# A fused quantised feed-forward and window-attention pass: rounding split in two, a new order of the turn's steps, and one product moved to GpSimd

## The edit

The rounding is split into `fp4_steps` (scaling and the grid steps) and `fp4_sums` (the two additions that form the levels). For the hidden values the second piece now comes after the attention's turn, sum and copy; the norm of the tokens comes after that too. The last product of the hidden values (levels by signed scales, into `hq`) is computed on GpSimd, with a new semaphore `leveled` before it; the vector engine's token rounding waits for that product before it writes the shared buffers. TensorE runs the down products before the transposes of `xq`, and the scalar engine takes absolute values and signs of the tokens after the band and the value copies.

```diff
-def fp4_rounds(nc, dve, xabs, nb, b):
+def fp4_steps(nc, dve, xabs, nb, b):
     ...
     nc.vector.tensor_scalar(up, up, WHOLES, WHOLES, ALU.add, ALU.subtract)
     nc.vector.tensor_scalar(ab, ab, 4.0, PAIRS_OF, ALU.max, ALU.add)
     dve.drain()
+
+
+def fp4_sums(nc, dve, nb, b):
+
+    ab, lev, up = b["ab"][:, 0:nb, :], b["lev"][:, 0:nb, :], b["up"][:, 0:nb, :]
     nc.vector.scalar_tensor_tensor(out=lev, in0=lev, scalar=HALVES, in1=up, op0=ALU.subtract, op1=ALU.add)
     dve.drain()
     nc.vector.scalar_tensor_tensor(out=lev, in0=ab, scalar=PAIRS_OF + 6.0, in1=lev, op0=ALU.subtract, op1=ALU.add)
...
 # TensorE
+                if has(even - 1, NCH):
+                    downs(even - 1)
                 if has(even, NCH):
                     turn_x(even)
-                if has(even - 1, NCH):
-                    downs(even - 1)
...
 # scalar engine
+                if one:
+                    make_band(t - 1)
+                if now:
+                    v_copies(t)
                 if has(even, NCH):
                     signs_of_x(even)
...
-                if one:
-                    make_band(t - 1)
-                if now:
-                    v_copies(t)
...
 # GpSimd
+            def quantise_hidden(c):
+                pool.wait_ge(leveled, upto(c))
+                pool.wait_ge(hq_ps, upto(c - 1, CT))
+                pool.drain()
+                nc.gpsimd.tensor_tensor(out=blocks(hq[:, :, :]), in0=buf["lev"][:, :, :],
+                                        in1=sg[:, :, :], op=ALU.mult).then_inc(hq_sb, 1)
...
                     bias(t)
+                if has(even - 1, NCH):
+                    quantise_hidden(even - 1)
                 if has(even, NCH):
                     signed(even, signs_x, scale_x, signed_x, sgx, CT * NBX)
...
 # vector engine
                 dve.wait_ge(absed_x, upto(c))
-                fp4_rounds(nc, dve, axx[:, :, :], CT * NBX, buf)
+                dve.wait_ge(hq_sb, upto(c - 1))
+                fp4_steps(nc, dve, axx[:, :, :], CT * NBX, buf)
+                fp4_sums(nc, dve, CT * NBX, buf)
...
             def round_hidden(c):
                 dve.wait_ge(absed_h, upto(c))
-                fp4_rounds(nc, dve, ax[:, :, :], CT * NBH, buf)
+                fp4_steps(nc, dve, ax[:, :, :], CT * NBH, buf)
 
             def quantise_hidden(c):
+                fp4_sums(nc, dve, CT * NBH, buf)
                 dve.wait_ge(signed_h, upto(c))
-                dve.wait_ge(hq_ps, upto(c - 1, CT))
-                nc.vector.tensor_tensor(out=blocks(hq[:, :, :]), in0=buf["lev"][:, :, :],
-                                        in1=sg[:, :, :], op=ALU.mult).then_inc(hq_sb, 1)
-                dve.drain()
+                dve.drain().then_inc(leveled, 1)
...
-                if has(even - 1, NCH):
-                    quantise_hidden(even - 1)
-                if has(even, NCH):
-                    tokens_norm(even)
                 if has(odd - 1, NCH):
                     rows_norm(odd - 1)
                 if one:
...
                 if has(t + 1, NT):
                     x_copy(t + 1)
+                if has(even - 1, NCH):
+                    quantise_hidden(even - 1)
+                if has(even, NCH):
+                    tokens_norm(even)
                 if has(even, NCH):
                     quantise_tokens(even)
```

More of the change, by code:

```diff
@@ L1057, in fp4_levels @@
     absed()
-    fp4_rounds(nc, dve, xabs, nb, b)
+    fp4_steps(nc, dve, xabs, nb, b)
+    fp4_sums(nc, dve, nb, b)
 def quantised_window_pass(nc, X, E, fp4, w, const, first, later):
@@ L1091, in quantised_window_pass @@
         scale_h, signs_h, signed_h, hq_sb = (kf.sem(n) for n in ("scale_h", "signs_h", "signed_h", "hq_sb"))
+        leveled = kf.sem("leveled")
         xq_ps, xq_T = kf.sem("xq_ps"), kf.sem("xq_T")
```

## The computation

```python
def fp4_quant_dequant(x):              # blocks of 16 along the last dim
    xb = x.reshape(shape[:-1] + (shape[-1] // BLOCK, BLOCK))
    scale = jnp.maximum(jnp.max(jnp.abs(xb), axis=-1, keepdims=True) / 6.0, 1e-12)
    xn = xb / scale
    idx = jnp.searchsorted(_MID, jnp.abs(xn))
    return (_GRID[idx] * jnp.sign(xn) * scale).reshape(shape)   # grid 0 .5 1 1.5 2 3 4 6
...
gate = fp4_linear(x, w_gate)           # x: 2048 x 128 per sequence, weights 352 x 128
y = fp4_linear(x, w_up)
h = jax.nn.silu(gate) * y
return fp4_linear(h, w_down)
...
x = x + _L0_attn_ref(_layernorm(x, axis=-1), ...)
x = x + _L0_ffn_ref(_layernorm(x, axis=-1), ...)
x = x + _L1_attn_ref(_layernorm(x, axis=-1), ...)   # begins with _mha over windows of 32
x = x + _L1_ffn_ref(_layernorm(x, axis=-1), ...)
```

## Where the time went without the edit

| | |
|---|---|
| median of 3 runs | 1850.68 us (1847.11 to 1971.58) |
| profiled execution | 1847.38 us |
| span of its slowest core (core 1) | 1845.6 us |
| spans of the 8 cores | 1833.2 to 1845.6 us |
| fused block, by the products on `hq` | first at 722.7 us, last at 939.5 us, 8 of them |
| busy, whole span | PE 1611.9, DVE 1409.9, ACT 1428.0, POOL 590.5 us |
| 835.00 to 852.50 us (an even turn, 17.5 us) | PE 14.10, DVE 15.09, ACT 9.10, POOL 5.16 us, granted clock 0.90 |
| 852.50 to 865.20 us (the odd turn behind it, 12.7 us) | PE 11.92, DVE 9.06, ACT 12.19, POOL 2.73 us, granted clock 1.00 |

### One profiled run, no edit

One profiled execution on the slowest core, in us unless ns is written; L12 is line 12 of the kernel. 1 busy time (PEld: TensorE's weight loads), 2 busy tenths in 40 slices (PEclk: granted clock), 3 DMA queues, 4 the chain that ended last, 5 costly groups with the idle time before them and its releaser, 6 DMA issues. The chain is left out here.

```text
span 1845.6 us, 53767 instructions; the slowest of 8 cores (1833.2 to 1845.6 us)
## 1 busy us (share of the span) xinstructions
PE 1611.9 (87%) x22173; PEld 1007.2 (55%) x22173; DVE 1409.9 (76%) x2270; ACT 1428.0 (77%) x2655; POOL 590.5 (32%) x844
## 2 busy tenths in 40 slices
PE   4699999999999984798896599747999999999996
PEld 2233333333333333576775478634777777777775
DVE  6799999999999965777653545437888887888872
ACT  3499999999999984576664367525998998998985
POOL 1000000000000000222222400027787787877870
PEclk8799999999999996899898899869999999999997
DMA  4400010010000005000002200001010111110000
GB/s 107 147 2 2 2 37 2 2 37 1 2 2 2 2 1 132 20 2 2 3 2 49 69 12 7 6 28 44 19 34 14 39 25 40 25 50 14 2 2 8
DMA packets 62243, 45.95 MB, mean 25 GB/s; under 512 B 27172, under 2 KB 57320, under 8 KB 61232
## 3 DMA queue, kind: packets, MB, share of 16 engines
q1 hardware_dynamic: 60416, 41.73, 8.3%
q10 hardware_dynamic: 1584, 0.79, 0.2%
HBM read 34.31 MB, written 8.19 MB: 23 GB/s over the span
## 5 line engine op out<-in xcount | busy, mean ns | idle before, releaser
L896 DVE TENSOR_REDUCE fa_mxb<-fa_pM 128x2 f32<-128x1024 f32 x512 | 587.7, 1216 | 23.6 <-PE fa_pM L767 23.4
L884 ACT ACTIVATE fa_pexp<-fa_pS 128x512 f32<-128x512 f32 x1024 | 546.4, 596 | 38.2 <-PE fa_pS L809 20.3
L823 PE MATMUL fa_pO<-fa_pexp,A_vst 128*32 128x256 f32 x4096 | 329.9, 391 | 7.0 <-ACT fa_oS L873 5.4
L809 PE MATMUL fa_pS<-A_qst,A_kst 51*128 51x256 bf16 x2048 | 274.8, 274 | 2.6 <-ACT A_qst L861 2.3
L767 PE MATMUL fa_pM<-A_kst,A_qst 51*128 51x512 bf16 x1024 | 251.3, 389 | 21.2 <-DVE fa_mxb L896 7.2
L809 PEld LDWEIGHTS fa_pS<-A_qst,A_kst 51*128 51x128 bf16 x2048 | 94.2, 95 | 227.8 <-ACT fa_pexp L884 186.1
L706 POOL CAST fa_mpart<-fa_mx 128x8 bf16<-128x8 f32 x32 | 6.3, 198 | 573.4 <-DVE fa_mx L900 573.4
L2468 POOL TENSOR_TENSOR D_qc<-D_qc,D_qs 128x256 f32<-128x256 f32 x256 | 178.0, 728 | 3.8 <-DVE D_ss L2368 3.6
L823 PEld LDWEIGHTS fa_pO<-fa_pexp,A_vst 128*32 128x32 f32 x4096 | 83.3, 108 | 133.4 <-issue 77.4
L2094 PE MATMUL D_pj<-D_wqk,D_xs 128*128 128x512 f32 x256 | 139.2, 632 | 6.0 <-DVE D_xs L2355 3.0
L2503 POOL TENSOR_TENSOR D_qn<-D_qc,D_rn 128x512 f32<-128x512 f32 x128 | 129.4, 1043 | 0.2 <-POOL D_qc L2468 0.2
(11 more groups left out here) (298 smaller groups left out, 3226.7 us busy)
## 6 DMA issues: line engine op xcount, KB each, us to landing
D_wqk<-L_ffn_Wqkv SPq DMA_DIRECT2D x6, 1024.0 KB, 6.5
stack_parts<-A_parts SPq DMA_DIRECT2D x24, 192.0 KB, 3.1
D_wv<-L_ffn_Wqkv SPq DMA_DIRECT2D x6, 512.0 KB, 8.0
D_wo<-L_ffn_Wo SPq DMA_DIRECT2D x6, 512.0 KB, 4.2
A_qst<-stack_parts SPq DMA_DIRECT2D x12, 192.0 KB
A_kst<-stack_parts SPq DMA_DIRECT2D x12, 192.0 KB
D_w<-L_ffn_W SPq DMA_DIRECT2D x6, 341.0 KB
stack_parts<-A_parts SPq DMA_DIRECT2D x24, 64.0 KB, 1.8
```

The costliest lines, as they stand in the source:

```text
L809: last = nc.tensor.matmul(score_bank(i)[:, half * QS:(half + 1) * QS], kst[rows, par, j // 2, keys], qst[rows, par, j // 2, q0:q0 + QS], s ...
L823: last = nc.tensor.matmul(pO[32 * j:32 * j + 32, to], vst[:, n // NQ % 2, 2 * kt + half, j, :], pe_[:, kt % 2, j, cols], start=(kt == 0 an ...
L884: nc.scalar.activation(pe_[:, kt % 2, j, :], score_bank(place["scores", n, kt, j]), ACT.Exp, scale=float(HD0) ** -0.5).then_inc(e_sb, 1)
L896: nc.vector.tensor_reduce(mxb[:, n % 2, qt, 2 * jj:2 * jj + 2, kb], pair_bank(i), AX.X, ALU.max).then_inc(max_sb, 1)
```

## A guess before measuring

The prediction took TensorE's passage past the scores and transposes in the fused block's even turns as the bound. Eight turns at 0.6 to 1.4 us give 5 to 11, likeliest 8 us off 1849: 1841 us, range 1834 to 1850.

## On the chip

The kernel needs nearly the same time, 0.4% less.

The changed kernel took 1839.99 us (median of 11 runs, 1834.59 to 1967.69), the kernel before 1847.11 us beside it (11 runs): ratio 0.996, 95% interval 0.9948 to 0.9972, so 0.4% or 7 us faster. A few runs of either kernel are some 6% longer; the ratio leaves these disturbed ones out. A second run of both kernels side by side gave the same, 0.9953 (0.9928 to 0.9978).

What follows compares the result with a forecast made beforehand.

Steps and rivals of the forecast that it cites:

- TensorE stands 3.27 us for the copy of the next tile: Fused block's even turns: TensorE waits 3.27 us ahead of the scores; the copy would end near 842.0 instead of 845.41 us.
- the inner-layer transposes start about 1.4 us earlier: Even turns on TensorE: the transposes, at 847.14 us before, can start about 1.4 us earlier, held by GpSimd's last product.
- GpSimd needs for the last product what its equal-sized multiply takes, 1.39 us.: Even turns, hidden values' last product: 1.39 us on GpSimd against 0.89 us on the vector engine, ending near 845.7 us.
- So what counts is when TensorE gets past the scores and the transposes.: Even turns: past the copy wait TensorE runs almost back to back and paces the odd turn; no separate size given.
- the token quantisation gains 0.3 to 0.9 us: Even turns, vector engine: token quantisation, ending at 850.18 us before, ends only 0.3 to 0.9 us earlier.
- 0.6 to 1.4 us in each of eight turns.: Fused block's eight even turns: each gets 0.6 to 1.4 us shorter, 5 to 11 us in all, likeliest 8 us.
- A denser TensorE may lose some of it to a lower granted clock.: TensorE: with fewer gaps it may get a lower granted clock and lose part of the gain; no size given.
- The rival: Even turns: GpSimd's late product delays token rounding and transposes about 1 us each turn, 1858 us; no chance of its own.

## Review

### Why the prediction was right in its number and wrong in how it comes about

The prediction said 1841 us (1834 to 1850), against 1849 us before; measured were 1839.99 us, ratio 0.996 (0.9948 to 0.9972). The number held, but the gain per turn that it was added up from did not come, and the gain came where the prediction had put none: that the sums agree is luck.

**The main cause of the outcome.** The new order of work lets TensorE run ahead of the vector engine, which pays only where TensorE sets the pace; and the product on GpSimd costs a good part of that again. With all of the change but that product, which stayed on the vector engine, the fused block took 266.1 us; with the product on GpSimd 271.4; before the change 278.7. So the orders gave 12.6 us and the move to GpSimd took back 5.3, which leaves 7.3 us, the measured 7 us. The first of these traces is from another chip than the two others. The cost of the move rests on turns that have nearly all the same length on every core; the 12.6 us are less sure in size, since they include two stretches that the kernel before ran at a lower clock; the changed kernel, on the same chip as the kernel before, ran them at full clock too.

- That in an even turn the vector engine works without a gap, while TensorE stands 3.27 us for the copy of the next tile: right. With the copy ahead of the rounding sums this wait is gone.
- That the inner-layer transposes start about 1.4 us earlier: right. They start 10.66 us behind the softmax sums in place of 12.14, 1.48 us earlier, and are held by GpSimd's product, as was said (2.04 us of waiting).
- *"GpSimd needs for the last product what its equal-sized multiply takes, 1.39 us."* Too short: it took 1.67 us in all eight turns, also in the last one, where no tensor_scalar stood beside it. The product still ended 10.61 us behind the softmax sums, against a forecast of 10.7, because the sums ahead of it ended 0.2 us sooner than forecast and the hand-over was shorter: misses that cancelled.
- *"So what counts is when TensorE gets past the scores and the transposes."* This step failed. TensorE got past the scores and the transposes earlier, and the even turn grew all the same, from 17.83 to 18.70 us in the turn read here: 0.60 us in the vector engine's list behind the softmax sums, and 0.26 us ahead of them, where the scalar engine comes to the exponentials later behind the maximum. The turn ends with the maximum, which stands behind the token quantisation in that list, so TensorE's slack does not shorten it.
- That the token quantisation gains 0.3 to 0.9 us, though a tensor_scalar beside a busy GpSimd is slow: this step failed too. It ended 15.78 us behind the softmax sums in place of 15.18, 0.6 us later; in two of the five even turns it was 1.0 us. The collision was named, but charged with 0.8 us at most (about 1.05 us of product and drain taken away, less a gain of 0.3 at least); it cost 1.42: the norm of the tokens, two tensor_scalars right behind the two sums that form the levels, starts together with the product (840.00 and 840.01 us) and takes 2.02 us in place of 0.60. That is more than the 0.89 us of the product and the 0.16 us behind it, which left the vector engine; the other 0.2 us lie in somewhat longer gaps between the instructions. With the norm moved ahead of the two sums it took 0.60 us again, and the next tensor_scalar took 1.25 us in place of 0.17. With the product on the vector engine the norm took 0.60 us and even turns 18.2 us, against 18.7 to 19.1 with it on GpSimd. The prediction had read the slowness as a factor (1.59 us against 0.51). It is a wait: in the trace that it read, the two tensor_scalars of 704 columns both ended 0.39 us behind the GpSimd multiply beside them.
- The Trainium skill, page "SBUF — State Buffer", section "SBUF: two separate sides", states that VectorE and GpSimd share a pair of ports as an exclusive lock: whoever starts first keeps it for the whole instruction, and a VectorE instruction in a two-port mode, or with two inputs from SBUF, then blocks fully. The traces agree in two places: the 16-column tensor_scalar ended 0.03 us behind the end of GpSimd's product, and the reduce beside the same product kept its 0.42 us. Which of the two had the ports first at the norm can't be read from starts of 840.00 and 840.01 us.
- *"0.6 to 1.4 us in each of eight turns."* Failed. The five even turns behind the first maximum became 0.5 to 1.2 us longer (17.8 us to 18.7 to 19.1 in the steady ones), 4.9 us together on core 1, since the vector engine's list sets their length. About 0.3 us of each comes with the new orders, which alone give 18.2 us, and the rest with the product on GpSimd. What TensorE had gained at the transposes it spent waiting for the vector engine, 0.94 us of it ahead of the gates. The gain lies in four other stretches: the start (1 to 3 us), the first interval (14.8 to 12.1), one odd turn at a lower clock (17.3 to 12.9) and the last even turn, which has no tokens to quantise (14.0 to 11.1, of which 0.9 us is the product that now falls behind its end and is waited for in the next turn). On core 1 these are 1.0, 2.7, 4.4 and 2.9 us, and the other odd turns give 1.5; less 4.9 that makes, but for rounding, the block's 7.5 us there. The prediction's sum of 8 us met the measured 7 us because these happen to weigh as much as it had put into eight equal turns.
- Of the start, the down products ahead of the token transposes are the cause: 50.9 to 53.1 us came down to 47.6 to 49.0 with that edit alone, and went back to 52.0 to 54.3 with that edit undone. In the first interval neither order alone did it (13.4 to 15.3 us with the down products moved, 12.7 to 14.3 with the vector and scalar order); both together gave 12.0 on all eight cores. The last even turn is the vector and scalar order's: 12.0 us with it alone on the cores at full clock.
- *"A denser TensorE may lose some of it to a lower granted clock."* It did not: the mean granted clock rose from 0.942 to 0.946 to 0.948 to 0.953. A stretch at the lower level (granted clock 0.50, 1.2 GHz) meets both kernels at the attention products that stand beside the ninth maximum. Before, they began at 882.09 us, 0.8 us behind the maximum, in a turn that TensorE fills completely, and 17.3 us came of 13. In the changed kernel they began at 875.22 us, 3.75 us ahead of the maximum, and the turn was no longer than one at full clock. With the down products moved alone the 17.3 us stayed on one core read (17.26 at granted clock 0.86). With the vector and scalar order alone that turn took 12.9 us on six of the eight cores, 14.9 and 16.2 on the other two: that order is what takes it away, though these two kernels ran on another chip. Both the kernel before and the changed one showed the same pattern in a second trace, so it is no luck of one execution.
- The rival, a late product that holds up the token rounding and the transposes (1858 us), did not come by its cause: the product ended at 841.68 us and the rounding began at 843.72, right behind its own scales. But the rounding did begin later, 12.65 us behind the softmax sums in place of 12.05, held by the slow norm, and the even turns grew by about what this rival had said of them. What kept the time down are the gains in the other stretches.

Not settled: on two other chips, where the kernel before took 1867 and 1872 us, the single edits' times carry more than their blocks show (0.8% for the down products alone, with a block 0.8 us shorter), and the whole change was not run there. The new orders of the vector and of the scalar engine were never run apart from each other.

### What to carry to other kernels

Moving an operation to GpSimd is charged with what stands beside it on the vector engine: look at which instructions will run during it, and price the first tensor_scalar there as held until GpSimd's instruction ends, as in three places of these traces. Here 0.89 us moved away cost 1.42 us. To tell a wait from a slow-down in a trace, compare the ends of the two instructions and not only their lengths. An earlier start for an engine that isn't the bound of a turn buys nothing in that turn, but it buys slack: count the turns by who fills them, the first and last ones and those at a lower clock separately, before a gain per turn is multiplied.

### What the runs showed that was not expected

- A tensor_scalar beside a GpSimd multiply is not slowed in proportion to its size but held to the multiply's end: 16 columns took 1.25 us in place of 0.17, while a reduce of 256 columns beside it kept 0.42 us. With 704 columns it ended 0.39 us behind the multiply's end.
- GpSimd's multiply of 128x704 took 1.39 us where one input is a scale repeated over 16 columns, and 1.67 us where both inputs are full.
- The granted clock has a pattern that came again in a second trace of the same kernel (17.2 to 17.6 us in the same odd turn, on five cores each time), and another on a chip where many turns have 0.81 in place of 1.00, which makes an odd turn of the kernel with both orders 14.6 us in place of 12.9 and leaves its even turns at 17.7 to 18.1.
- Two edits of order that give 0.8 and 5.7 us of the block alone give 12.6 together, as medians from different chips.
